# Moving the low part of a split fp32 product from VectorE to GpSimd, and the order of the product's steps

**Trace summary.** How to read it: one execution, slowest core, us unless ns; L and a number is a source line. 1 busy time by engine, 2 the same in 40 slices (tenths; PEclk the granted TensorE clock), 3 DMA queues, 4 the chain that set the end, 5 groups by cost and what they waited for, 6 DMA issues and landing times.

```text
span 1184.8 us, 20961 instructions
## 1 busy us (share of the span) xinstructions
PE 1176.8 (99%) x6246; PEld 1006.8 (85%) x6247; DVE 943.0 (80%) x929; ACT 884.8 (75%) x1794; POOL 614.0 (52%) x1180
## 2 busy tenths in 40 slices
PE   8999999999999999999999999999999999999998
PEld 6888888888888888888888888888888888888887
DVE  6888778887888788778878887888788778877887
ACT  7777777777777777777777777777777777777773
POOL 2365555555455555555554555555545545554554
PEclk9999999999999999999999999999999999999999
DMA  7453433344443444433444434433333333333311
GB/s 267 131 174 107 145 121 112 118 149 135 124 128 132 129 124 133 151 110 120 141 142 124 124 127 139 124 106 134 114 106 114 133 107 106 121 127 106 107 71 72
DMA packets 43510, 149.77 MB, mean 126 GB/s; under 512 B 5722, under 2 KB 7131, under 8 KB 43484
## 3 DMA queue, kind: packets, MB, share of 16 engines
q1 hardware_dynamic: 40136, 141.12, 34.5%
q0 software_dynamic: 2304, 8.39, 4.5%
q10 hardware_dynamic: 1044, 0.01, 0.1%
HBM read 74.00 MB, written 75.50 MB: 126 GB/s over the span
## 4 chain that ended last, share of the span: by engine, by line
PE 98%; ACT 1%; DVE 0%; issue 0%; POOL 0%; DMA 0%; DVEq 0%; POOLq 0%
PE big_ps L405 77%; PE h_ps L364 19%; PE big_ps L417 0%; PE big_ps L444 0%; DVE h L509 0%; ACT xc L286 0%; ACT hw L309 0%; ACT x_copy L278 0%; POOL hw L741 0%; DVE signT L550 0%; PE idle_ps L417 0%; ACT w_sign L319 0%; DMA ys<-in_fside_8xS 0%; PE big_ps L431 0%; ACT hi L294 0%
## 5 line engine op out<-in xcount | busy, mean ns | idle before, releaser
L405 PE MATMUL big_ps<-signT,hi 128*128 128x512 f32 x2032 | 639.8, 395 | 1.3 <-DVE signT L550 0.8
L405 PE MATMUL big_ps<-signT,lo 128*128 128x512 f32 x2032 | 628.8, 390 | 0.0
L309 ACT ACTIVATE hw<-h,lnw_t 128x128 f32<-128x128 f32 x1016 | 311.7, 389 | 267.1 <-DVE h L509 267.1
L769 POOL TENSOR_TENSOR rstd_side<-var_side,neg_half 32x4 f32<-32x4 f32 x128 | 275.3, 2151 | 399.7 <-DVE var_side L545 399.7
L405 PEld LDWEIGHTS big_ps<-signT,lo 128*128 128x128 f32 x2032 | 381.5, 188 | 81.2
L405 PEld LDWEIGHTS big_ps<-signT,hi 128*128 128x128 f32 x2032 | 372.4, 188 | 73.5 <-issue 1.8
L509 DVE TENSOR_TENSOR h<-h_ps,bias_dev 128x1024 f32<-128x1024 f32 x128 | 156.7, 1224 | 224.2 <-PE h_ps L364 224.2
L364 PEld LDWEIGHTS h_ps<-subj_w,xc 128*128 128x128 f32 x2048 | 249.7, 193 | 11.8 <-issue 2.3
L364 PE MATMUL h_ps<-subj_w,xc 128*128 x2048 | 251.1, 276 | 1.0 <-ACT xc L286 1.0
L775 POOL COPY rstd<-rstd_side 32x1 f32<-32x1 f32 x512 | 198.9, 388 | 23.8
L759 POOL COPY sq_side<-sq_turn 32x32 f32<-32x32 f32 x512 | 120.9, 236 | 128.9 <-DVE sq_turn L535 113.2
(11 more groups left out here) (61 smaller groups left out, 336.8 us busy)
## 6 DMA issues: line engine op xcount, KB each, us to landing
out<-ys SPq DMA_DIRECT2D x127, 512.0 KB, 2.9
first_xs<-in_x SPq DMA_DIRECT2D x64, 512.0 KB, 4.0
w_rows<-in_x SPq DMA_DIRECT2D x64, 512.0 KB, 4.0
out<-out_shift POOLq DMA_DIRECT2D x16, 512.0 KB, 5.3
w_rows<-in_L_ffn_weight SPq DMA_DIRECT2D x8, 512.0 KB, 9.5
subj_w<-in_L_cond_weights SPq DMA_DIRECT2D x1, 512.0 KB, 4.9
out_gain<-in_L_ffn_gamma SPq DMA_DIRECT2D x1, 512.0 KB, 13.1
w_rows<-in_L_ffn_ln_bias SPq DMA_DIRECT2D x1, 512.0 KB, 6.7
```

The costliest lines, as they stand in the source:

```text
L309: last = nc.scalar.activation(hw[:, par, k * P:(k + 1) * P], h[:, par, k * P:(k + 1) * P], ACT.Copy, scale=lnw_t[:, k:k + 1])
L405: return nc.tensor.matmul(big_ps[:, par, o:o + HALF], part[:, par, k * P:(k + 1) * P], signT[:, k, o:o + HALF], start=(k == 0 and part is hi),
L769: nc.gpsimd.tensor_tensor(rstd_side[:], var_side[:], neg_half[0:Q, :].broadcast_to([Q, NQ]), ALU.pow).then_inc(rstd_side_done, 1)
```

**Starting point.**

| what | value |
|---|---|
| time, median of 3 runs | 1186.66 us (1186.63 to 1189.01) |
| the profiled execution's own time | 1186.67 us |
| span in the profile of that execution | 1184.8 us |
| granted TensorE clock, mean | 1.0 (2.4 GHz) |
| busy share of TensorE matmul, VectorE, ScalarE, GpSimd | 99%, 80%, 75%, 52% |
| share of the chain that ended last on TensorE | 98% |
| L527, VectorE `lo`, 127 times | 1215 ns each |
| L769, GpSimd power for the deviation, 128 times | 2151 ns each on average |
| L775, GpSimd spread copies, 512 times | 388 ns each |
| L759, GpSimd gather copies, 512 times | 236 ns each |

**Task.**

```python
def cond(x, subjects, weights, bias):            # x: (128, 128, 1024), weights: (8, 128, 128)
    out = jnp.einsum('bct,bcd->bdt', x, weights[subjects])
    return out + bias[subjects][:, :, None]

def ffn(x, weight, gamma, beta, ln_weight, ln_bias):
    mean = jnp.mean(x, axis=-1, keepdims=True)
    var = jnp.mean(jnp.square(x - mean), axis=-1, keepdims=True)
    xn = (x - mean) * jax.lax.rsqrt(var + 1e-05) * ln_weight + ln_bias
    out = jnp.einsum('bsk,ok->bso', xn, jnp.sign(weight))
    return out * jnp.max(jnp.abs(weight)) * gamma + beta

result = x + ffn(cond(x, ...), ...)
```

**Patch.** The subtraction for `lo` moves from VectorE to GpSimd for batches 5 to 127. On GpSimd it stands after the spread copies of batch b (the end of `inverse_deviation(b)`) and before the gather copies of batch b + 1. `large_product` does its 16 steps with `hi` first and its 16 steps with `lo` after them, and the wait for `lo` now stands between the two. `last_large_product` is as it was: it waits for `hi` and `lo` of batch 127 before its first step.

```diff
@@ -50,6 +50,7 @@
 LATE = 16
 DOTS = 4
 APART = 4
+LOW_ON_POOL = 5
 
 
 def adaln_ffn(nc, x, subject, bias, cond_w, weight, gamma, beta, ln_w, ln_b, out):
@@ -369,13 +370,15 @@
             def large_product(b, par, steady):
 
                 pe.wait_ge(hi_done, b + 1)
-                pe.wait_ge(lo_done, b + 1)
                 if steady:
                     pe.wait_ge(big_read, b - 1)
                 for k in range(K):
-                    for part in (hi, lo):
-                        for o in (0, HALF):
-                            last = product_step(par, k, part, o)
+                    for o in (0, HALF):
+                        product_step(par, k, hi, o)
+                pe.wait_ge(lo_done, b + 1)
+                for k in range(K):
+                    for o in (0, HALF):
+                        last = product_step(par, k, lo, o)
                 last.then_inc(big_done, 1)
 
             def first_large_product():
@@ -676,7 +679,6 @@
                 variance(i)
                 add_x(i - 1, u - 1, stores, late)
                 between(i + 1, u + 1)
-                low_part(i + 1, (u + 1) % 2, True)
                 sum_partitions(i + 1)
 
             def early_work(b, u):
@@ -706,7 +708,6 @@
                 add_x(i - 1, i - 1, (i - 1) // 2, True)
                 if i + 1 < B:
                     shift_x(i + 1, i + 1)
-                    low_part(i + 1, (i + 1) % 2, True)
                     sum_partitions(i + 1)
 
             dve.wait_ge(rstd_done, B)
@@ -781,9 +782,20 @@
                 pool.wait_ge(y_stored[b % 2], 16 * (b // 2 + 1))
                 pool.dma_start(out[b, :, :], out_shift[:], accum_op=ALU.add).then_inc(late_shifted, 16)
 
+            def low_part(b):
+
+                pool.wait_ge(rstd_done, b)
+                pool.wait_ge(hi_done, b + 1)
+                pool.wait_ge(big_done, b - 1)
+                nc.gpsimd.tensor_tensor(lo[:, b % 2, :], hw[:, b % 2, :], hi[:, b % 2, :].bitcast(f32),
+                                        ALU.subtract).then_inc(lo_done, 1)
+                pool.wait_ge(lo_done, b + 1)
+
             gather_squares(0, first=True)
             for b in range(B):
                 inverse_deviation(b, b % 2, b >= 2)
+                if LOW_ON_POOL <= b + 1 < B:
+                    low_part(b + 1)
                 if b + 1 < B:
                     gather_squares(b + 1)
                 n, rest = divmod(b - (LATE + 3), APART)
```

**Forecast.** The prediction took TensorE, busy for 99% of the span, to bound the kernel. It added a stall of 2.3 us at the last product to 1186.7 us, giving 1189.0 us, range 1187.4 to 1190.4.

**Effect.** The kernel needs nearly the same time, 0.25% more.

| | before | after the change |
|---|---|---|
| median | 1187.01 us (1186.19 to 1189.36, 20 runs) | 1189.24 us (1188.44 to 1193.6, 20 runs) |
| ratio of after to before | | 1.0025, 95% interval 1.0019 to 1.0031 |
| the profiled execution's own time | 1186.67 us | 1192.7 us |
| its span | 1184.8 us | 1190.7 us |

The kernel became slower: by 0.25% as the ratio has it, by 0.19% or 2.2 us from median to median (that of before is now one of 20 runs, 1187.01 us, where three had given 1186.66 us).

The account below looks back on a forecast made before the run.

Parts of the forecast that it names:

- The side of the bound: Whole kernel: 1189.0 us, right at the bound of 0.2%; slower by over 0.2% 0.52, within 0.2% 0.43, faster 0.05.
- The pace of the product: TensorE's product steps: no matmul added or removed, each step loads its own weights in either order, so the same pace.
- The slack in the steady loop: Steady loop: `lo` ready near 1167.1, product starting at 1166.51, low half beginning near 1170.2, three microseconds later.
- VectorE's freed time: VectorE in each batch: loses 1.2 us of work, but isn't the limit, so nothing is gained.
- The stall at the end: Before the last product: `lo` on GpSimd ends near 1176.2, so TensorE stands still about 2.3 us.
- The rival that the copies would end half a microsecond sooner: Last batch, spread copies without VectorE's `lo` beside them: stall 1.8 us, time near 1188.4 us; no separate chance given.
- The deviation of batch 127: End of the kernel: it slips too, but comes about when the first column part does.
- The early batches: First batches of the kernel: the change should cost nothing to half a microsecond.

**Why the prediction was right.**

The main cause of the outcome: the last of the 128 products waits for `lo` before its first step, with no other matmul to run meanwhile. GpSimd can begin that subtraction only after its spread copies and needs 2.35 us for it, so TensorE starts the last product 2.18 us later than before. With that one subtraction put back on VectorE and all else of the change kept, the kernel took 1186.87 us against 1186.65 us before; with the whole change it took 1189.24 us against 1187.01 us.

- The side of the bound. The forecast was 1189.0 us, with a chance of 0.52 for slower by over 0.2% and 0.43 for within 0.2%. The stall of 2.2 us is 0.19% by itself, and the ratio came out at 0.25% with an interval from 0.19% to 0.31%. The size of the loss was worked out; that it fell on the side with the larger chance was close to a coin's toss.
- The pace of the product. The prediction said that the order of the steps doesn't matter for TensorE. With the order alone changed the kernel took 1186.61 us against 1186.65 us. Right.
- The slack in the steady loop. It said that `lo` would be ready about 0.6 us after the product's first step and three microseconds ahead of its low half. That was read from a stretch where GpSimd's power takes 3.05 us. There `lo` came 0.39 us after the first step and 3.35 us ahead of the low half; in 105 of the batches, where the power was mostly 2.04 us, it came 0.3 to 0.7 us ahead of the first step. Right, with more room than was said for most batches; TensorE took 1141.82 us from its second projection to its last, against 1141.84 us before. With the move alone, and the old order, the kernel took 1195.4 us: the late batches then stall for 6.2 us in all. So the slack that the order gives is worth that much, and the move without it loses 1195.4 - 1186.65 = 8.75 us.
- GpSimd and VectorE holding each other up. The power took 1.01 us with no addition of VectorE beside it and up to 3.05 us when the additions of `x` and of the shift ran, both of which read two operands from SBUF. The Trainium skill says, in "SBUF — State Buffer", section "SBUF: two separate sides", that GpSimd and such instructions of VectorE share a port pair and that one blocks the other for its whole length. By that rule the moved subtraction would be safe only where VectorE runs no such instruction; the trace agrees: beside it VectorE sums squares, takes `h`, drains a product or, once, turns a small tile, and 123 subtractions took 2.35 to 2.41 us. VectorE's own subtraction reads two operands from SBUF as well, and taking it away from beside the spread copies took the four of them from 1.78 to 1.88 us down to 0.83 to 0.91 us in most batches.
- VectorE's freed time. It said that nothing is gained from it. VectorE's busy time fell by 129.2 us and 100.7 us of it came back as waiting for ScalarE's squares. Right.
- The stall at the end. It summed spread copies that end at 1173.66 and an estimated 2.5 us to a stall of 2.3 us. Measured were 2.18 us: the copies started as long after the last projection as before (7.89 us), took 0.83 instead of 0.97 us, and the subtraction took 2.35 us. Two steps from engine to engine that the sum left out, 0.08 us ahead of the subtraction and 0.11 us behind it, made up for two thirds of these two differences; that the sum is so close owes something to this. The rival that the copies would end half a microsecond sooner was right in kind and too large: they ended 0.14 us sooner, since VectorE's subtraction had run beside them for only 0.3 us in this batch.
- The deviation of batch 127. It said that this slips too, but comes about when the first column part does. With the gap filled by idle matmuls, and so at the full clock, its copies ended at 1180.27, 0.3 us after the first part's last matmul (1179.94), and the end of the kernel waited for the last part: VectorE stood idle 0.97 us for it. Right.
- The early batches. It allowed up to half a microsecond there. `lo` of batch 5 came 2.0 us after the first step, the latest of all, and still ahead of the low half; nothing was lost.
- What it left out: a lowered clock behind the gap. In one profiled execution of the change this cost 1.69 us. It isn't in the median: with the gap filled by idle matmuls the granted clock stayed at 1.00 and the kernel took 1189.17 us. But it may be one reason why six of the 20 runs lie above 1190.5 us, five of them with a mean granted clock of 0.998 or 0.999, and why the ratio, at 1.0025, is higher than the 1.0019 of the medians. That stays open.

**What to carry to other kernels.**

Work that moves to a slower engine off the critical path can be free in every steady batch and still cost at the last one, where no other work stands between the result and its use. So read the end of the kernel (and its start) by their own rows, and keep the fast engine for the last batch: here that alone gave back the loss (1186.87 us against 1186.65 us). It gave no gain either: work taken off an engine that doesn't set the pace buys nothing by itself. And where a late operand is only the second half of a sum, take the other half first: it hid 6.2 us here.

**What the runs showed of the hardware.**

A gap of 2.02 us in TensorE's work, after more than a millisecond without one, was followed in one profiled execution by seven steps in a row that came 0.43 us apart instead of 0.23 us and by a granted clock of 0.66 over the next 5 us, which then returned to full; with the gap filled by idle matmuls it stayed at 1.00. In the trace of the kernel with the move alone it stayed at 1.00 behind gaps of 1.78 us (at 70.64) and 1.64 us (at 1182.38). That is one execution of each, and in 13 of the 20 executions of the change the mean granted clock was 1.0, so the fall doesn't seem to come each time. The Trainium skill, in "TensorE: Matmul & The Clock Gate", section "What's actually happening", says that TensorE's clock falls from 2.4 to 1.2 GHz when it has been idle; the trace agrees in kind.

The start of the kernel can vary as much as this change costs: in the profiled execution of the change a small load, issued before anything that was changed, landed 13.0 us after its issue instead of 9.2 us. GpSimd's first multiplication began 2.0 us later for it, the second projection 2.05 us later and the last one 2.03 us later. Two single traces that differ by 5.9 us thus held only 2.2 us of the change.
